# Far samples of a deformable convolution: their places by arithmetic, and eight look-ups ahead of a list's gathers

## What was changed

- The table of places (info_out, four numbers for each of 288 samples, read back by the i_sel look-ups) goes. A far sample's row, column, point and group are worked out by division of its index on GpSimd.
- Each list is prepared as a whole: eight look-ups of offsets, spaced among that arithmetic, then indices and corner weights of all eight rounds at once ([128, 8, ...] operations). The number of look-ups is eight whatever the number of rounds. A round keeps the gathers, three operations on the gathered values, two copies of indices and the scatter.
- prepare(e + 1) follows list e; prepare(0) comes before the wait for the end of the value stores.
- The masked modulation mf goes: the dense path takes in the corners that the hats cover also for far samples, and the list leaves these corners out (held, edge).
- In the value stage GpSimd normalises six steps (the odd ones below 12) instead of 20, and ScalarE 26 instead of 12. The flags of epoch 0 come at step 10 instead of 7.
- Group 1's tap terms and the second half of group 0's weights come ahead of the group loop.

```diff
-                    nc.vector.scalar_tensor_tensor(out=mf[:, s.place], in0=reach[:], scalar=1.0,
-                                                   in1=off[:, s.place, :, :, 2],
-                                                   op0=ALU.is_le, op1=ALU.mult).then_inc(det_step, 1)
...
-                    nc.vector.tensor_tensor(my[:], hat[:, :, :, KG:], mf[:, s.place].unsqueeze(1)
+                    nc.vector.tensor_tensor(my[:], hat[:, :, :, KG:], off[:, s.place, :, :, 2].unsqueeze(1)
...
-                for v in (*range(1, V_LAST, 2), *range(V_LAST, GROUPS)):
+                for v in range(1, V_FIRST, 2):
                     normalise(v)
...
-                def look_up():
-                    gather(i_sel[:], info_out, pos[:, 0:1], fetched)
-                    gather(o_sel[:], off_now[0], pos[:, 1:2], fetched)
+                def look_up(t, off_at):
+                    gather(o_sel[:, t, :], off_now[0], off_at, fetched[t % 2])
+                def whole(n, to, src, of):
+                    then(nc.gpsimd.tensor_scalar(place[:, to, 0:n], place[:, src, 0:n], 1.0 / of, 0.5 / of - 0.5,
+                                                 ALU.mult, ALU.add))
+                    then(nc.gpsimd.tensor_scalar(place[:, to, 0:n], place[:, to, 0:n], HALF_UP, HALF_UP,
+                                                 ALU.add, ALU.subtract))
+                def remains(n, to, src, part, of):
+                    then(nc.gpsimd.tensor_scalar(place[:, to, 0:n], place[:, part, 0:n], -float(of), None, ALU.mult))
+                    then(nc.gpsimd.tensor_tensor(place[:, to, 0:n], place[:, to, 0:n], place[:, src, 0:n], ALU.add))
...
+                def corner_weights(n, flagged):
+                    step(nc.gpsimd.tensor_tensor(wm[:, 0:n], o_sel[:, 0:n, 2], flagged, ALU.mult))
...
+                    then(nc.gpsimd.tensor_tensor(w4[:, 0:n], w4[:, 0:n], held[:, 0:n], ALU.mult))
+                def gather_corners(index):
+                    then(nc.gpsimd.tensor_copy(idx1[:], index))
                     for dx in range(2):
-                        gather(gath[:, dx, :], table, idx[:], gathered, dx * YP * C)
+                        gather(gath[:, dx, :], table, idx1[:], gathered, dx * YP * C)
+                def far_round(weights, place, look_ahead):
                     pool.wait_ge(gathered, 32)
                     clear(gathered)
...
+                    then(nc.gpsimd.tensor_tensor(gsum[:], corners, weights.unsqueeze(3).to_broadcast([P, 2, 2, CG]),
                                                  ALU.mult))
+                    look_ahead()
                     then(nc.gpsimd.tensor_tensor(gsum[:, 0], gsum[:, 0], gsum[:, 1], ALU.add))
+                    pool.wait_ge(scattered, 16)
+                    clear(scattered)
+                    step(nc.gpsimd.tensor_copy(sidx1[:], place))
                     then(nc.gpsimd.tensor_tensor(gval[:], gsum[:, 0, 0], gsum[:, 0, 1], ALU.add))
...
+                def prepare(e, slot):
+                    n = b * EPOCHS + e
+                    pool.wait_ge(key_ready, count(5 * n + 5))
...
+                    def fetch(t):
+                        if t >= 2:
+                            pool.wait_ge(fetched[t % 2], 16 * (t // 2))
+                        look_up(t, far_at[:, slot, 1, t:t + 1])
+                    fetch(0)
+                    then(nc.gpsimd.tensor_copy(place[:, 0], far_at[:, slot, 0, 0:ROUNDS]))
+                    fetch(1)
+                    whole(ROUNDS, 1, 0, KG)
+                    fetch(2)
...
+                    corner_weights(ROUNDS, far[:, slot, 0:ROUNDS])
...
+                prepare(0, 0)
+                for slot in range(VROWS):
+                    pool.wait_ge(vrow_out[slot], count((b + 1) * (4 * GROUPS)))
...
+                        far_list(RING_E * i + slot, slot)
+                        prepare(RING_E * i + slot + 1, (slot + 1) % RING_E)
...
-                    weights(s.q, 1)
+                    if not isinstance(s.q, int) or s.q > 0:
+                        weights(s.q, 1)
...
-                        if v == V_LAST:
-                            weights(0, 0)
+                        if v in (V_LAST, V_LAST + 4):
+                            weights(0, (v - V_LAST) // 4)
...
-                    if slot % 2 == 0 and (not isinstance(v, int) or v < V_LAST):
+                    if slot % 2 == 0 or not isinstance(v, int) or v >= V_FIRST:
...
                 each_step(dve, value)
+                tap_terms(first_spot(1))
                 each_group(dve, group)
```

More of the change, by code:

```diff
@@ L68 @@
 AHEAD_V = RING - 1
-INFO = 4
 LEAD = 7
@@ L83 @@
 V_FIRST, V_LAST = 12, 24
+V_ACT = V_FIRST // 2 + GROUPS - V_FIRST
+ROUNDS = 8
 AHEAD_OFF = LEAD + 1
@@ L170, in group_scales @@
     nc.vector.tensor_scalar(shift, gv[:, 3:4], -1.0, None, ALU.mult).then_inc(part, 1)
[L173 to L184, removed]
 class Fixed:
@@ L264, in fixed_tiles @@
     made(nc.gpsimd.tensor_scalar(fixed.first_at[:, :, 0], fixed.first_at[:, :, 0], line, None, ALU.add))
+    made(nc.gpsimd.tensor_scalar(fixed.first_at[:], fixed.first_at[:], -1.5, None, ALU.add))
 def fixed_bias(nc, pool, fixed, bom, parts, w_in, bias_split):
@@ L443, in _ @@
                 sp.dma_start(nbias[row * WS:(row + 1) * WS, :, half, :], src).then_inc(bias_in, 16)
[L444 to L447, removed]
             sp.wait_ge(no_ready, count(1))
@@ L913, in _, with deformable @@
             norm(2 * PAIRS - 1, 1, 1, (PAIRS - 1) // 2)
-def deformable(nc, x, attended, fixed, vals, off_out, key_out, info_out, far_sums, out):
+def deformable(nc, x, attended, fixed, vals, off_out, key_out, far_sums, out):
     with ExitStack() as ctx:
@@ L967, in deformable @@
         xv = prod[:, 0].rearrange("p t c -> p (t c)")[:, 0:XVS * COLS * H].rearrange("p (s r y) -> p s r y", s=XVS, r=COLS)
-        pos = sb("pos", [P, 2], I32)
         is_far = sb("is_far", [P, 1])
[L970 to L974, removed]
+        rest_at = sb("rest_at", [P, 1], I32)
+        o_sel = sb("o_sel", [P, ROUNDS, 3])
+        place = sb("place", [P, 7, ROUNDS])
+        loc = sb("loc", [P, ROUNDS, 2])
+        low = sb("low", [P, ROUNDS, 2])
+        centre = sb("centre", [P, ROUNDS, 2])
+        side = sb("side", [P, 3, ROUNDS, 2])
+        edge = sb("edge", [P, 2, ROUNDS, 2])
         first_e = sb("first_e", [P, 2])
         sum_e = sb("sum_e", [P, 1])
[L977 to L981, removed]
+        wm = sb("wm", [P, ROUNDS])
+        wy = sb("wy", [P, ROUNDS, 2])
+        w4 = sb("w4", [P, ROUNDS, 2, 2])
+        held = sb("held", [P, ROUNDS, 2, 2])
+        idxf = sb("idxf", [P, 2, ROUNDS])
+        idx = sb("idx", [P, ROUNDS + 1], I32)
+        sidx = sb("sidx", [P, ROUNDS], I32)
+        idx1 = sb("idx1", [P, 1], I32)
+        sidx1 = sb("sidx1", [P, 1], I32)
         gath = sb("gath", [P, 2, PAIR])
@@ L1047, in deformable @@
         gathered = ctx.enter_context(nc.semaphore("gathered"))
-        fetched = ctx.enter_context(nc.semaphore("fetched"))
+        fetched = [ctx.enter_context(nc.semaphore(f"fetched{par}")) for par in range(2)]
         scattered = ctx.enter_context(nc.semaphore("scattered"))
         off_stored = sem("off_stored")
+        no_index = sem("no_index")
         block = ctx.enter_context(nc.Block())
@@ L1166, in store_found @@
                     n, par = b * GROUPS + s.q, s.place % 2
-                    sp.wait_ge(det_step, count(3 * n + 3))
+                    sp.wait_ge(det_step, count(2 * n + 2))
                     if not isinstance(s.q, int):
@@ L1265, in _ @@
             pool.sem_inc(far_done, RING_E)
+            nc.gpsimd.memset(idx[:], 0).then_inc(no_index, 1)
+            pool.wait_ge(no_index, count(1))
             with pool.Fori(0, B) as b:
@@ L1282, in normalise @@
                         pool.sem_inc(pool_passed, 1)
-                        if v - XVS < AHEAD_OFF:
-                            pool.wait_ge(om_done, count(b * GROUPS + v - XVS + 1))
-                            pool.sem_inc(pool_passed, 1)
+                        pool.wait_ge(om_done, count(b * GROUPS + v - XVS + 1))
+                        pool.sem_inc(pool_passed, 1)
                     nc.gpsimd.tensor_scalar(xv[:, v % XVS], lines[:, v * COLS:(v + 1) * COLS, :], gn[:, 0:1], gn[:, 1:2],
-                                            ALU.mult, ALU.add).then_inc(vn_ready[1] if v < V_LAST else vn_late, 1)
-                for v in (*range(1, V_LAST, 2), *range(V_LAST, GROUPS)):
+                                            ALU.mult, ALU.add).then_inc(vn_ready[1], 1)
+                for v in range(1, V_FIRST, 2):
                     normalise(v)
-                for slot in range(VROWS):
-                    pool.wait_ge(vrow_out[slot], count((b + 1) * (4 * GROUPS)))
-                    pool.sem_inc(pool_passed, 1)
                 steps, off_now = [0], [None]
@@ L1330, in epoch_base @@
                     then(nc.gpsimd.tensor_copy(sum_e[:], sum_at[:, bass.ds(b * EPOCHS + e, 1)]))
[L1332 to L1344, removed]
```

(155 more changed lines are left out.)

14 lines of the change are left out of this document (2 added, 12 removed).

## The computation

```python
x = x + _L0_conv_ref(_gn(x), ...)          # attention
x = x + _L1_conv_ref(_gn(x), ...)          # below

v = xt @ value_proj_w.T + value_proj_b
om = xt @ offset_mask_w.T + offset_mask_b
off = om[..., :G * K * 3].reshape(N, H, W, G, 3 * K)[..., :2 * K].reshape(N, H, W, G, K, 2)
mask = ...                                  # the other K numbers of each group
loc_x = px + DIL * kx + off[..., 0] * OFFSET_SCALE
loc_y = py + DIL * ky + off[..., 1] * OFFSET_SCALE
# four corners around (loc_y, loc_x), weighted bilinearly, zero outside the image
sampled = corner(y0i, x0i, ...) + corner(y0i, x0i + 1, ...) + corner(y0i + 1, x0i, ...) + corner(y0i + 1, x0i + 1, ...)
out = jnp.einsum('nhwkgc,nhwkg->nhwgc', sampled, mask_t).reshape(N, L, C) @ output_proj_w.T + output_proj_b
```

## Where the time went without the edit

| what | value |
|---|---|
| median of 3 runs | 3146.19 us (3132.41 to 3151.75) |
| the profiled execution | 3148.91 us, its span 3147.2 us |
| busy over the span: PE, DVE, ACT, POOL | 2708.4 us (86%), 2685.1 us (85%), 1789.2 us (57%), 1268.0 us (40%) |
| software DMA queue (the indirect DMAs) | 15168 packets, 8.36 MB, 2.2% of 16 engines' span |
| normalising four lines (128 x 512), mean | GpSimd 931 ns, ScalarE 807 ns |
| ScalarE's hats, per operation, mean | 1096 ns and 993 ns (line 1586), 766 ns (line 1590) |
| rounds in all lists (scatters, line 1364) | 52 in 16 lists |
| indirect look-ups before | 68 of i_sel (1096 ns), 68 of o_sel (1064 ns) |

### One profiled run, no edit

The page is one execution under the profiler, slowest core; times in us unless marked ns, Lnnn a source line. Parts: engine busy times, 40 slices in busy tenths (PEclk is TensorE's granted clock), DMA queues, the critical chain, the costliest instruction groups (busy, mean ns, idle before and its releaser), DMA issues.

```text
span 3147.2 us, 78097 instructions
## 1 busy us (share of the span) xinstructions
PE 2708.4 (86%) x22424; PEld 2186.9 (69%) x22424; DVE 2685.1 (85%) x6553; ACT 1789.2 (57%) x3476; POOL 1268.0 (40%) x1837
## 2 busy tenths in 40 slices
PE   1898989999999999998677999899867879999999
PEld 0565656666666666666566888888866778889888
DVE  3788888888888888888657999989987779999998
ACT  0788888888888888888142334333302333334331
POOL 3333333333333333332526344743640554554541
PEclk9999999999999999999888999999989899999999
DMA  7999998788788878887763454454444544444443
GB/s 184 168 157 169 157 166 131 145 138 147 134 151 142 142 145 139 146 134 139 219 190 103 140 151 140 126 159 136 116 128 145 171 126 127 137 130 126 135 114 110
DMA packets 429629, 453.44 MB, mean 144 GB/s; under 512 B 80781, under 2 KB 346397, under 8 KB 428420
## 3 DMA queue, kind: packets, MB, share of 16 engines
q1 hardware_dynamic: 414276, 442.74, 62.8%
q0 software_dynamic: 15168, 8.36, 2.2%
HBM read 294.58 MB, written 156.62 MB: 143 GB/s over the span
## 4 chain that ended last, share of the span: by engine, by line
DVE 26%; issue 10%; DMA 6%; PE 5%; DVEq 2%; POOL 2%; ACT 1%; SPq 0%; POOLq 0%; ACTq 0%
DVE prod L1734 19%; DMA vring<-vals 2%; DVE tt L1718 2%; DVE my L1713 2%; DMA vring<-attended 1%; PE sum_ps L1484 1%; DVE x L1745 1%; PE sum_ps L1532 1%; PE wt_ps L1462 1%; DVE x L1649 1%; DMA vals<-vring 1%; DVE reach L1670 1%; PE om_ps L1447 1%; DMA o_sel<-off_out,pos 1%; PE sum_ps L1433 1%
## 5 line engine op out<-in xcount | busy, mean ns | idle before, releaser
L755 ACT ACTIVATE prob<-sbias,nmax 128x256 f32<-128x256 f32 x2048 | 922.3, 501 | 179.7 <-DVE nmax L848 168.2
L848 DVE CUSTOM_DVE_ANT_0 sbias<-s_ps,nbias 128x256 f32<-128x256 f32 x2048 | 769.3, 419 | 215.9 <-PE s_ps L640 206.9
L1734 DVE TENSOR_TENSOR prod<-vring,wt_ps 128x1920 f32<-128x1920 f32 (+3 forms) x512 | 900.7, 1811 | 14.3 <-DMA vring<-vals 11.9
L1484 PE MATMUL sum_ps<-ident,prod 128*128 128x128 f32 x6400 | 750.3, 274 | 26.5 <-DVE prod L1734 26.0
L1484 PEld LDWEIGHTS sum_ps<-ident,prod 128*128 128x128 f32 x6400 | 718.1, 141 | 68.2 <-DVE prod L1734 43.3
L653 PE MATMUL pt_ps<-ident,prob 128*128 128x128 f32 x4096 | 640.2, 279 | 132.0 <-ACT prob L755 131.4
L653 PEld LDWEIGHTS pt_ps<-ident,prob 128*128 128x128 f32 x4096 | 454.3, 141 | 258.9 <-DVE probT L857 145.7
L1586 ACT ACTIVATE hat<-off,one_col 128x576 f32<-128x576 f32 x128 | 140.3, 1096 | 622.4 <-DVE tt L1718 622.4
L573 POOL CAST parts<-qk 128x1024 bf16<-128x1024 f32 x64 | 66.4, 1037 | 853.3 <-ACT qk L748 853.3
L640 PE MATMUL s_ps<-stack 96*128 96x256 bf16 x2048 | 396.2, 274 | 9.0 <-DMA stack<-parts_dram 8.1
L857 DVE COPY probT<-pt_ps 128x512 f32<-128x512 f32 x512 | 351.3, 686 | 1.8 <-PE pt_ps L653 1.8
(11 more groups left out here) (183 smaller groups left out, 3451.7 us busy)
## 6 DMA issues: line engine op xcount, KB each, us to landing
stack<-parts_dram SPq DMA_DIRECT2D x768, 128.0 KB, 7.3
vring<-vals SPq DMA_DIRECT2D x270, 320.0 KB
parts_dram<-parts SPq DMA_DIRECT2D x64, 768.0 KB, 3.3
off_out<-off SPq DMA_DIRECT2D x64, 432.0 KB
strips<-x SPq DMA_DIRECT2D x68, 256.0 KB, 3.6
far_sums<-nothing SPq DMA_DIRECT2D x64, 256.0 KB, 3.6
attended<-on SPq DMA_DIRECT2D x256, 64.0 KB
x<-x SPq DMA_DIRECT2D x64, 256.0 KB
```

The costliest lines, as they stand in the source:

```text
L755: ins = nc.scalar.activation(prob[:, n % 4, half, :], sbias[:, n % SBIAS, half, :], ACT.Exp, bias=nmax[:, n % SBIAS, half:half + 1], scale ...
L848: ins = nc.vector.tensor_tensor_reduce(out=sbias[:, n % SBIAS, half, :], in0=s_ps[:, n % 2, half, :], in1=nbias[:, h, half, :], scale=1.0, ...
L1484: mm = nc.tensor.matmul(sum_ps[:, par, r * H:(r + 1) * H], prod[:, r % 2, dx, dy * C:(dy + 1) * C], ident[:], start=(r + dx + dy == 0), st ...
L1734: nc.vector.tensor_tensor(prod[:, r % 2, first:last].rearrange("p a (t c) -> p (a t) c", c=CG), vring[:, at:at + wide].rearrange("p a (t c ...
```

## On the chip

Run time went down by 1.7%.

The changed kernel takes 3090.0 us (3085.53 to 3093.44, 4 runs) against 3141.43 us before (3132.41 to 3151.75, 4 runs). The ratio is 0.9833, with a 95% interval of 0.9806 to 0.9860: 1.7% faster, 51 us. The profiled execution's span went from 3147.2 to 3088.9 us, 58.3 us less; the profiled execution before was one of the longer ones (3148.91 us).

The account below looks back on a forecast made before the run. VectorE was taken to set the group loop's pace, with GpSimd's late lists holding it up through TensorE. From 3146 us, minus 28 (masking), 30 (lists) and 8 (tap terms), plus 10 (ScalarE), came 3090 us, between 3058 and 3122 us.

Parts of the forecast that it names:

- VectorE's waits for late lists: Group loop: VectorE's reach waits up to 16.5 us behind late far sums; with shorter rounds group 1 hardly waits.
- ScalarE's share: Normalising: ScalarE works alone from line 12 on and makes a set of hats in between, adding 10 us.
- The term for the lists: GpSimd's far lists: prepared look-ups and weights let a list of three end after some 30 us, saving 30 us for both images.
- the moved tap terms: Group 1's three tt per image and the my before them move into the wait ahead of the loop, saving 8 us.
- A round: GpSimd's list: about 16 us a round, estimated to fall to 7 to 8 us with look-ups and weights made beforehand.
- A preparation: GpSimd, per list: some 45 small operations and eight look-ups, estimated at 30 us.
- The fear that slow GpSimd operations would make every list late: Preparation: operations of 0.9 instead of 0.3 us make it about 55 us, total about 3190 us; slower by over 1%: chance 0.05.
- the mask counted as a pure saving of 28 us: VectorE's masking of the modulation: some 50 of 64 instructions of 0.56 us lie in the group loop, saving 28 us.

## Looking back

### Why the prediction was right, and where its sum was not

The time was forecast as 3090 us and came out at 3090.0 us. That VectorE's waits for late lists would go was right. That the sum met the time to the microsecond was luck: by the rows the mask was priced some 23 us too high, the lists some 14 us and ScalarE's share up to 10 us the other way.

**The main cause: the lists of far samples no longer end late.** VectorE's reach had waited 16.45, 7.26 and 15.96 us in the loops behind late lists, and these waits came down to 0.8 us in all, 39 us less. The first list of each image is now prepared (32 us) while the value stage still runs. With that single piece moved back behind the value stage the kernel took 3147.09 us, ratio 1.0009 to the kernel before: all of the gain was lost, and VectorE waited 28.9 and 27.1 us. These waits are longer than the 16.45 and 15.96 us behind the first lists before, so this shows that the place of the preparation decides, and not what the place alone is worth. From the other side, the kernel before with no list worked at all took 3092.06 us against 3144.32 us, so the lists had cost it some 52 us.

**The term for the lists was too small.** The forecast put 30 us on them. TensorE's three waits for far sums, 35.8 us together, were known; 30 us is what the two behind the first lists come to (15.26 and 13.87 us), and the one of 6.67 us in the middle of image 0 was left out. VectorE's own waits, which follow TensorE's, were the longer ones: 39.7 us, of which 39 went. A cost of another kind was not seen at all: 26 additions of GpSimd for the next image ran beside one my of VectorE, which took 18.3 us; in the changed kernel the longest my takes 10.0 us, 8 us less. That late lists bring this about is argued and not shown, since without any lists such a run of additions stood beside a my too, which took 1.56 us. On the other side one my and three tt beside the additions became some 4 us longer. Together this is some 44 us. With the mask put back, and everything else of the change in place, the kernel gained 47.5 us; some 8 us of that belong to the moved tap terms, which leaves 39 us for the lists and the new split of the normalising.

**The estimates behind that term held.** A round was put at 7 to 8 us, and took 6.8 us. A preparation was put at 30 us, and took 32 us (29 to 33 us in all 16). The fear that slow GpSimd operations would make every list late did not come true: single operations of the preparations took up to 1.8 us, but most 0.2 to 0.3 us, and TensorE waited for no list.

**The step that failed: the mask counted as a pure saving of 28 us.** The masking instruction went from 50 groups of the loops, and with it 0.47 us of VectorE's time in each (its 0.56 us overlapped the next instruction), 23.5 us. But it had also packed the modulation: my had read a dense tile, and now it reads every third number of the offsets. Its median went from 1.05 to 1.35 us, 0.30 us in each of 60 groups, 18 us. With my reading neighbouring numbers instead the kernel took 3074.42 us, 16 us less than the changed one. So the mask's removal was worth about 5 us by the rows, and 7 us between the runs with and without it, which lies within their spread. The diff showed the stride; I had priced only the instruction that went. The masking instruction had itself read with that stride, so the packing was paid for there.

**ScalarE's share was overestimated.** The forecast set 10 us against ScalarE's normalising without GpSimd's help from step 12 on. The two value stages went from 78.19 to 78.29 us and from 78.01 to 78.95 us, although the tap terms of group 1 (4.3 us each) now stand in them too. These lie in the wait for the first columns, which in image 0 fell from 5.80 to 1.07 us, so that the move is worth about 4 us in each loop, 8 us in all as forecast. The value stage as a whole lost at most 1 us. What ScalarE's part of it is was not tried alone, since the stage also lost its maskings and gained the preparation.

By these numbers the sum reads: 39 us from VectorE's waits for late lists, 8 from the long my, 8 from the moved tap terms and 5 from the mask net of its stride, less 4 for the longer my and tt beside the additions. These are 56 us, against 58 us between the two profiled spans and 51 us between the medians.

### What to carry to other kernels

Work that a late engine does between a signal and a deadline should be split by what it needs: here the indices and weights needed only the flags, not the stored values, and with the preparation of the first list left behind the stores nothing of the gain remained, although the rounds were as short. The offsets' store shows the other side of it: an instruction that waits for a late engine at the head of a queue holds up all that stands behind it. An instruction that is taken out may also have been a packing step: look at the layout that its reader gets instead, and price the reader anew (1.05 to 1.35 us here). An engine's work can also be charged inside another engine's instruction, so compare the longest instruction of a group with its median, not only the waits.

### What the runs showed of the hardware

**A stride of three 4-byte numbers costs VectorE time.** The tensor_tensor of 128x864 took 1.05 us with a dense second input and 1.35 us with a stride of 12 bytes, 0.35 ns for each element of a partition. The masking instruction shows the same: 0.56 us with the stride against 0.45 us for its twin found, which reads a dense table, 0.38 ns for each of 288 elements.

```profile
L1672 DVE SCALAR_TENSOR_TENSOR mf<-reach,off x64: 542/558/580, 1588.8 to 2992.9; 128x288 f32<-128x288 f32 x64
L1675 DVE SCALAR_TENSOR_TENSOR found<-reach,keytab x64: 443/451/489, 1589.2 to 2993.4; 128x288 f32<-128x288 f32 x64
```

The Trainium skill, page "SBUF — State Buffer", in the section on Door 1 (the DMA port swizzle), says that SBUF is read in lines of 16 bytes, that a line needs two or more hits for full bandwidth, and that one can stride up to 4 fp32 for free. By the last clause my would have stayed at 1.05 us; the runs here say 1.35 us, and the measurement decides. The clause on two hits fits the runs: at 12 bytes a step a line of 16 bytes is hit 1.33 times on average, an estimate from that page's figure.

**GpSimd's additions can hold up a VectorE instruction for many microseconds.** In the timeline of the kernel before, 26 additions of GpSimd ran without a gap, and a my with both inputs in SBUF ended 0.9 us after the last of them (2280.25 + 31.94 = 2312.2 us). Products, whose weights come from PSUM, ran beside the additions at their usual pace. The changed kernel and the three made from it show it again: in each a my of 8.8 to 10.0 us ended 0.9 to 1.2 us after the last of 26 such additions.

```profile
2280.25 31.94 POOL L1272 TENSOR_TENSOR x<-x,bproj_sb 128x512 f32 x26 [3.80 <-issue]
...
2294.80 18.31 DVE L1713 TENSOR_TENSOR my<-hat,mf 128x864 f32<-128x864 f32 x1
```

In the run without lists such additions ran beside my and tt too, and there they only made them somewhat slower:

```profile
2193.75 23.07 POOL L1272 TENSOR_TENSOR x<-x,bproj_sb 128x512 f32 x16
2194.39 1.56 DVE L1713 TENSOR_TENSOR my<-hat,mf 128x864 f32<-128x864 f32 x1
...
2196.09 5.99 DVE L1718 TENSOR_TENSOR tt<-hat,my 128x864 f32<-128x864 f32 x3
```

The my took 1.56 us, and three tt 5.99 us, 2.0 us each instead of 1.05 us. The additions beside them took 2.1 us each instead of 1.28 us, so there the two engines held up each other, while the additions beside the my of 18.3 us kept their 1.25 us. The Trainium skill, page "SBUF — State Buffer", section "Who interferes with whom", has a VectorE instruction with two SBUF inputs contend with a GpSimd instruction that reads SBUF, and the one that issues first hold the shared ports for that instruction. The tt and additions of 2 us agree with it; the my of 18.3 us stood through 14 additions that began after it, which a lock of one instruction doesn't explain. What decides between the two cases was not tried and stays open.
